# Fp16 high halves of groups 1 and 2 made by ScalarE, and the steps of every engine placed anew

### What does this kernel compute?

```python
x = x + _L0_conv_ref(_ln_c(x), ...)          # "ab": norm a; projection, B/C/dt state mixing, norm, W_out
t = t + _L0_ffn_ref(_ln_t(t), ...)           # norm b; gate, 8 experts, hidden 128
x = x + _L1_conv_ref(_ln_c(x), ...)          # "cd": norm c; squares pooled over 3 x 3, x / sqrt(pool)
t = t + _L1_ffn_ref(_ln_t(t), ...)           # norm d; gate, 8 experts, hidden 256

def _ln_t(v, eps=1e-05):
    m = jnp.mean(v, axis=-1, keepdims=True)
    s = jnp.var(v, axis=-1, keepdims=True)
    return (v - m) / jnp.sqrt(s + eps)
...
dA = dt * A
KV = jnp.einsum('bls,blhp->bhsp', B_ssm, V * dA[..., None])
y = jnp.einsum('bls,bhsp->blhp', C_ssm, KV) + V * D_param[None, None, :, None]
```

### What was edited?

For groups 1 and 2 (`SHARED`) ScalarE makes the high fp16 part of norms `a` and `b` (steps `high_a`, `high_b`) and of `G2` (step `mixer`). The low part of norm `b` is a step `low_b` of VectorE's own, for every group. Nearly all steps of all engines stand at other half slots, the stores of the output 8 slots later, and the shifts of `cd` of groups 6 and 7 differ.

```diff
--- before.py
+++ after.py
@@ -56,30 +56,30 @@
 DEPTH = 2
 NO_FINAL = (-1, -1, -1, -1)
 PE_AT = dict(
-    ab=dict(turn_a=3.5, proj0=4.5, proj1=5.5, proj2=7.5, state=17, mixer=19.5, y0=21.5, y1=22.5, y_sums=23.5,
-           mix_out=26, turn_b=35, gate=38.5, send=42.5),
-    cd=dict(turn_c=14.5, pool0=16, turn_u=23, turn_d=27.5, gate=28.5, send=31),
-    final=(14.5, 15.5, 24.5, 26.5))
+    ab=dict(turn_a=3, proj0=5, proj1=6.5, proj2=7.5, state=16.5, mixer=19.5, y0=21, y1=22, y_sums=23.5,
+           mix_out=25.5, turn_b=35, gate=38.5, send=42.5),
+    cd=dict(turn_c=14.5, pool0=15.5, turn_u=22.5, turn_d=27.5, gate=28.5, send=31.5),
+    final=(13.5, 14.5, 23, 26))
 ACT_AT = dict(
-    ab=dict(sums_a=-16, turn_a=2.5, proj0=4, proj1=5.5, proj2=7, decay=10.5, y0=20.5, y1=21.5, sums_b=27, turn_b=37,
-           top2=39.5, send=41.5),
-    cd=dict(sums_c=9.5, turn_c=14.5, norms=20.5, sums_d=23, turn_d=27, top2=29, send=31.5),
+    ab=dict(sums_a=-17.5, high_a=-1.5, turn_a=3, proj0=4.5, proj1=5.5, proj2=6.5, decay=10.5, mixer=20, y0=20.5,
+           y1=21.5, sums_b=27.5, high_b=31.5, turn_b=36.5, top2=39.5, send=41.5),
+    cd=dict(sums_c=9.5, turn_c=14.5, norms=20.5, sums_d=23, turn_d=27, top2=29.5, send=30.5),
     final=NO_FINAL)
 DVE_AT = dict(
-    ab=dict(centre_a=-18, sums_a=-14.5, norm_a=-5.5, decay=8.5, values=13.5, state=17, mixer=20, y_sums=23.5,
-           mix_out=26.5, centre_b=27, sums_b=29.5, norm_b=32, top2=40, weights=41.5),
-    cd=dict(centre_c=8, sums_c=11, norm_c=12.5, pool0=17, pool1=18, pool2=18, pool3=19.5, turn_u=24, centre_d=24,
-           sums_d=24.5, norm_d=25, top2=28.5, weights=28.5),
-    final=(14, 14.5, 25, 27.5))
+    ab=dict(centre_a=-18, sums_a=-11, norm_a=-5, decay=8.5, values=14, state=17, mixer=20, y_sums=23.5, mix_out=26,
+           centre_b=26.5, sums_b=28.5, norm_b=31.5, low_b=33.5, top2=39, weights=41),
+    cd=dict(centre_c=8.5, sums_c=10, norm_c=12.5, pool0=15, pool1=16, pool2=17.5, pool3=19, turn_u=22.5,
+           centre_d=22.5, sums_d=23.5, norm_d=25.5, top2=30, weights=30.5),
+    final=(13.5, 14, 23, 26))
 POOL_AT = dict(
-    ab=dict(sums_a=-11, norm_a=-7.5, state=22.5, y_sums=22.5, sums_b=30),
-    cd=dict(sums_c=9, norm_c=13, scale=20, sums_d=24.5),
+    ab=dict(sums_a=-13.5, norm_a=-5, state=18.5, y_sums=24, sums_b=31.5),
+    cd=dict(sums_c=9, norm_c=10, scale=21.5, sums_d=24.5),
     final=NO_FINAL)
 SP_AT = dict(
-    ab=dict(decay=-18, send=29.5),
-    cd=dict(send=26.5, piece1=46.5, piece2=39, piece3=44.5),
+    ab=dict(decay=1.5, send=28.5),
+    cd=dict(send=21, piece1=34.5, piece2=35, piece3=31.5),
     final=NO_FINAL)
-STORE_AT = 34.5
+STORE_AT = 42.5
 AB_LEAD = 40.5
 
 
@@ -91,8 +91,9 @@
     return moe_start(1, g - 1) + E * CHUNKS[1]
 
 
+SHARED = (1, 2)
 AB_SHIFT = (0, 0, 0, 0, 0, 0, 0, 0)
-CD_SHIFT = (0, 0, 0, 0, 0, 0, 0.5, -2.5)
+CD_SHIFT = (0, 0, 0, 0, 0, 0, 0, -2)
 CD_LEAD = 1
 
 
@@ -596,6 +597,16 @@
             def ab(g, k):
                 if k == "sums_a":
                     squares("a", g)
+                elif k in ("high_a", "high_b"):
+                    if g in SHARED:
+                        L = k[-1]
+                        act.wait_ge(ln_v[L].sem, ln_v[L].at(g, 4))
+                        nc.scalar.activation(parts(L)[0], LN[L]["n"][:, :, :], ACT.Copy).then_inc(ln_v[L].sem, 1)
+                elif k == "mixer":
+                    if g in SHARED:
+                        act.wait_ge(gmix.sem, gmix.at(g))
+                        nc.scalar.activation(G2[:, 0, :, :].rearrange("p m n -> p (m n)"), a_bank(k, g)[:, :], ACT.Copy)\
+                            .then_inc(gmixS.sem, 1)
                 elif k == "turn_a":
                     evacuate_T("a", g, sA16, xTa[:, :])
                 elif k in ("proj0", "proj1", "proj2"):
@@ -977,12 +988,17 @@
                     return
                 v.tensor_tensor(d["n"][:, :, :], d["c"][:, :, :], per_tile(stat[L][:, 3, :], d["w"]), ALU.mult)\
                     .then_inc(ln_v[L].sem, 1)
-                dve.wait_ge(ln_v[L].sem, ln_v[L].at(g, 4))
-                v.tensor_copy(parts(L)[0], d["n"][:, :, :]).then_inc(ln_v[L].sem, 1)
-                if L in "bd":
-                    hi, lo = parts(L)
-                    dve.wait_ge(ln_v[L].sem, ln_v[L].at(g, 5))
-                    v.tensor_tensor(lo, d["n"][:, :, :], hi, ALU.subtract).then_inc(ln_lo[L].sem, 1)
+                if L == "d" or g not in SHARED:
+                    dve.wait_ge(ln_v[L].sem, ln_v[L].at(g, 4))
+                if L == "d" or g not in SHARED:
+                    v.tensor_copy(parts(L)[0], d["n"][:, :, :]).then_inc(ln_v[L].sem, 1)
+                if L == "d":
+                    low_half(L, g)
+
+            def low_half(L, g):
+                hi, lo = parts(L)
+                dve.wait_ge(ln_v[L].sem, ln_v[L].at(g, 5))
+                v.tensor_tensor(lo, LN[L]["n"][:, :, :], hi, ALU.subtract).then_inc(ln_lo[L].sem, 1)
 
             def top2(l, g, ps):
 
@@ -1094,8 +1110,9 @@
                                            op0=ALU.add, op1=ALU.add).then_inc(kvC.sem, 1)
                 elif k == "mixer":
                     hi, lo = (G2[:, s, :, :].rearrange("p m n -> p (m n)") for s in range(2))
-                    dve.wait_ge(gmix.sem, gmix.at(g))
-                    v.tensor_copy(hi, sA[:, :]).then_inc(gmixS.sem, 1)
+                    if g not in SHARED:
+                        dve.wait_ge(gmix.sem, gmix.at(g))
+                        v.tensor_copy(hi, sA[:, :]).then_inc(gmixS.sem, 1)
                     dve.wait_ge(gmixS.sem, gmixS.at(g, 1))
                     v.tensor_tensor(lo, sA[:, :], hi, ALU.subtract).then_inc(gmixS.sem, 1)
                     if g == 0:
@@ -1124,6 +1141,8 @@
                     square_sum("b", g)
                 elif k == "norm_b":
                     normalise("b", g, [])
+                elif k == "low_b":
+                    low_half("b", g)
                 elif k == "top2":
                     top2(0, g, sA)
                 elif k == "weights":
```

### Where does the old version spend its time?

How to read it: one execution, slowest core, us unless ns; L and a number is a source line. 1 busy time by engine, 2 the same in 40 slices (tenths; PEclk the granted TensorE clock), 3 DMA queues, 4 the chain that set the end, 5 groups by cost and what they waited for, 6 DMA issues and landing times.

```text
span 525.1 us, 12027 instructions
## 1 busy us (share of the span) xinstructions
PE 457.0 (87%) x4722; PEld 234.3 (45%) x4722; DVE 400.9 (76%) x848; ACT 362.7 (69%) x445; POOL 250.5 (48%) x217
## 2 busy tenths in 40 slices
PE   0467958854999999999999999999998989999995
PEld 0454434432455445544554455445444444444342
DVE  6767487899699969997899878897988676675332
ACT  2236447534787978897789869886788677777751
POOL 3322364381474375736483457343835453624314
PEclk9999968975999999999999999999999999999999
DMA  7000801600580058203830174007600760330341
GB/s 263 1 22 4 181 1 39 147 2 1 132 198 18 1 123 184 63 2 83 198 69 21 33 189 107 22 3 165 162 21 1 165 161 22 85 81 1 91 93 41
DMA packets 17303, 41.99 MB, mean 80 GB/s; under 512 B 2656, under 2 KB 7904, under 8 KB 17120
## 3 DMA queue, kind: packets, MB, share of 16 engines
q1 hardware_dynamic: 16608, 39.13, 30.9%
q0 software_dynamic: 640, 2.10, 1.3%
HBM read 38.60 MB, written 2.62 MB: 78 GB/s over the span
## 4 chain that ended last, share of the span: by engine, by line
PE 44%; DVE 26%; ACT 14%; issue 8%; DMA 3%; POOL 3%; SPq 0%; POOLq 0%; DVEq 0%; ACTq 0%
PE hP L846 18%; PE yP L865 16%; ACT H L684 5%; PE sA L698 5%; ACT L684 3%; ACT L573 3%; PE sC L698 2%; DMA WB<-w_scratch 2%; DVE YW L1201 2%; DVE xcen L957 2%; DVE nacc L1157 1%; DMA w_scratch<-wTs 1%; DVE ACC L1201 1%; POOL stat_b L492 1%; ACT nacc L653 1%
## 5 line engine op out<-in xcount | busy, mean ns | idle before, releaser
L684 ACT ACTIVATE H<-hP,K 128x1024 f32<-128x1024 f32 x192 | 210.0, 1112 | 49.5 <-PE hP L846 48.9
L846 PE MATMUL hP<-xT,w 128*64 128x512 f16 x1536 | 203.8, 388 | 4.8 <-ACT H L684 4.7
L865 PE MATMUL yP<-H,w 128*64 128x512 f32 x768 | 197.6, 595 | 5.4 <-DVE YW L1201 4.4
L550 POOL TENSOR_TENSOR ACC<-ACC,YW 128x512 f32<-128x512 f32 x96 | 128.9, 1359 | 84.6 <-DVE YW L1201 84.6
L846 PEld LDWEIGHTS hP<-xT,w 128*64 128x64 f16 x1536 | 84.4, 112 | 125.3 <-issue 63.4
L1201 DVE SCALAR_TENSOR_TENSOR YW<-yP,K,WB 128x512 f32<-128x512 f32 x96 | 70.3, 744 | 24.0 <-PE yP L865 20.3
L865 PEld LDWEIGHTS yP<-H,w 128*64 128x64 f32 x768 | 50.4, 137 | 33.2 <-issue 10.9
L1201 DVE SCALAR_TENSOR_TENSOR ACC<-yP,K,WB 128x512 f32<-128x512 f32 x32 | 23.5, 747 | 33.1 <-DMA WB<-w_scratch 19.0
L1157 DVE SCALAR_TENSOR_TENSOR nacc<-PAD,K,nacc 128x528 f32<-128x528 f32 x56 | 44.9, 803 | 1.4
L515 POOL TENSOR_TENSOR stat_n<-stat_n,neg_half 128x8 f32<-128x8 f32 x8 | 13.2, 1647 | 56.5 <-DVE stat_n L1105 56.5
L573 ACT ACT_TABLE_LOAD x21 | 26.9, 1283 | 7.8 <-DVE nacc L1157 4.3
(11 more groups left out here) (153 smaller groups left out, 621.1 us busy)
## 6 DMA issues: line engine op xcount, KB each, us to landing
WB<-w_scratch SPq DMA_DIRECT2D x128, 256.0 KB, 5.4
X<-in_x SPq DMA_DIRECT2D x8, 256.0 KB, 5.3
out<-X POOLq DMA_DIRECT2D x8, 256.0 KB, 2.8
WB<-in_m_W SPq DMA_DIRECT2D x1, 1024.0 KB, 9.2
WB<-in_m_W SPq DMA_DIRECT2D x1, 512.0 KB, 6.4
w<-in_m_W SPq DMA_DIRECT2D x1, 512.0 KB, 9.8
w_scratch<-wTs SPq DMA_DIRECT2D x16, 32.0 KB, 2.1
K<-in_consts SPq DMA_DIRECT2D x1, 453.5 KB, 7.0
```

The costliest lines, as they stand in the source:

```text
L550: pool.tensor_tensor(ACC[ACC_OF[m]][:, cols], ACC[ACC_OF[m]][:, cols], YW[:, u % 4, :], ALU.add).then_inc(summed, 1)
L684: nc.scalar.activation(H[:, s % RING, :], hP[s % 2][:, :], ACT.Gelu, bias=b1[l][:, e * ch + c:e * ch + c + 1], scale=1.0 / WS)\
L846: mm = nc.tensor.matmul(hP[s % 2][b * C:(b + 1) * C, hf * HALF:(hf + 1) * HALF], w1[l][:, sp, w, b * C:(b + 1) * C], xT[l][g % 2][:, hf * ...
L865: mm = nc.tensor.matmul(yP[hf][a * C:(a + 1) * C, :], w2[l][:, (2 * j + a) * ch + c, :], H[:, (2 * ch * j + 2 * c + a) % RING, hf * HALF:( ...
```

### How fast was the old version?

| what | value |
|---|---|
| time, median of 3 runs | 528.07 us |
| the profiled execution's own time | 526.9 us |
| its span | 525.1 us |
| TensorE (PE) busy | 457.0 us, 87% |
| VectorE (DVE) busy | 400.9 us, 76% |
| ScalarE (ACT) busy | 362.7 us, 69% |
| GpSimd (POOL) busy | 250.5 us, 48% |
| share of the ending chain | PE 44%, DVE 26%, ACT 14%, issue 8% |

### What happened to the run time?

New time over old: 0.9956, so close to no change.

The changed kernel takes 525.79 us (median of 6 runs, 524.97 to 526.19), the kernel before 527.88 us (median of 6, 527.37 to 529.21). The ratio is 0.9956, with a 95% interval of 0.9942 to 0.9971: 2.3 us faster. The profiled execution of after took 526.12 us, its span is 524.3 us.

The account below looks back on a forecast made before the run. VectorE was taken to bound the filling and TensorE the kernel from 157 us on. 528.1 us less 3.1 for casts removed, plus 0.5 for waits, new places counted as zero, gave 525.5 us, range 521.5 to 529.3.

Parts of the forecast that it names:

- the term that it counted as zero: All queues: the new places of steps, perhaps a microsecond either way in the filling, little in the filled stretch; counted zero.
- six casts taken off VectorE save their 3.1 us: Filling, groups 1 and 2: two norm casts and one image-matrix cast leave VectorE, 1.57 us a group, 3.1 us in all.
- the stretches where VectorE was busy 11.5 to 11.8 of 13 us: Filling, at 65, 105 and 118 us: VectorE bounds there, TensorE being busy only 6.2 to 7.4 us.
- ScalarE is busy only 5 of 13 us: Same stretches of the filling: ScalarE, busy about 5 of 13 us, has room for the six copies.
- 0.5 us lost by waits for ScalarE: VectorE's low parts now wait for ScalarE's copy where they followed VectorE's own cast; estimated 0.5 us lost.
- worth 2.6 us: Net gain forecast for the copies: 3.1 us of casts saved, less 0.5 us lost.
- take away no work: New places remove no work; with 0.8 of 53 us idle in the filled stretch, they give or cost little.
- The strongest way to the other side: In-order queues: one badly placed step stalls an engine 0.5 us in each of eight groups, 529.8 us; slower outcome's chance 0.15.

Follow-up runs that it names:

- two mixtures of the tables: Changed kernel, old places for the last groups: 531.35 us; kernel before without copies, new places for the last groups, SyncE's new places for every group: 533.28 us.
- a third: Kernel before, without ScalarE's copies, new places for the last groups only, SyncE's old and new tables mixed too: 544.87 us, ratio 1.0319.

### Why the time was right and its reason wrong

**The time.** 525.5 us was forecast and 525.79 measured, with faster by over 0.3% as the likeliest outcome. That was luck. The sum had a gain of 3.1 us that doesn't exist, and the term that it counted as zero is the whole of the gain.

**The main cause.** The kernel is faster because the steps stand at other places in the queues. With the new places and all casts back on VectorE it took 524.77 us where the kernel before took 528.49 (ratio 0.9932, interval 0.9910 to 0.9954), at least as much as the full change gives (525.79, ratio 0.9956). With ScalarE's copies alone, at the old places, it took 528.85 us (ratio 1.0008, interval 0.9992 to 1.0024).

**The step that failed: six casts taken off VectorE save their 3.1 us, "nearly all of it inside the stretch where VectorE bounds".** The durations were right (0.44 and 0.69 us). But of the six casts only two, those of norm b at 75.23 and 118.20 us, lie in the stretches where VectorE was busy 11.5 to 11.8 of 13 us; the others are at 22.56, 49.98, 52.26 and 88.53 us in the trace of before. There VectorE soon waited for something that a missing cast doesn't bring sooner: 1.10 us and 1.85 us for TensorE's products behind the casts at 22.56 and 49.98, and 3.73 us for the weights' DMA behind the low half that follows the cast at 88.53. So with two casts less ahead of it, the low half of group 1's image matrices started at 53.09 us in the changed kernel and at 52.99 before. On norm b, which is on the chain of waits, VectorE's next step needs the result that moved, and ScalarE's copy takes 0.63 us where the cast took 0.43.

That ScalarE is busy only 5 of 13 us says how much it can take, not what then stands behind it in its queue. The copy of norm b of group 2 waited there for VectorE, ahead of a pass that TensorE's next gate needed, and TensorE waited 2.00 us for that pass instead of 1.20. The Trainium skill, "Perfetto Trace Analysis", section "Optimizing Scalar/DVE Operations", says that where VectorE is saturated, moving some work to ScalarE may make sense. Here VectorE was busy 11.5 to 11.8 of 13 us in the stretches meant, and the move alone brought nothing (528.85 us against 528.49).

**The term mis-sized: 0.5 us lost by waits for ScalarE.** In the changed kernel VectorE waits 4.4 us ahead of the low half of the image matrices and 0.6 us ahead of that of norm b; with the copies at the old places 6.3 and 1.4 us. Much of that is time in which it waited before too, so these sums aren't the loss. The copies as a whole were to be worth 2.6 us; they gave nothing at the old places, and at the new places they cost 1.0 us by the medians (525.79 with, 524.77 without), 1.3 us by the ratios and 1.4 to 1.5 us by the traces. That loss is complete when the experts of layer 0 start on group 2, at 131.72 us instead of 130.21, and 0.8 us of it is the wait for the pass behind the copy of norm b. No run moved one copy alone.

**The step left out: the draining.** The prediction held that new places "take away no work" and so give little in the filled stretch, and counted them as zero. That held for the filled stretch (the experts of layer 0 start on group 6 within 0.1 us of before when the copies are left out) but the end has a third part, the draining, which the prediction never priced. There TensorE was idle 7.2 of 150 us before and 4.5 after; the busy digits of the page had shown it, with two 8s among the nines near the end. In the trace of the new places without copies the last gelu comes 2.7 us earlier than before. The two profiled executions took 524.26 and 526.90 us, 2.6 us apart, so that is all of their difference; the medians, 524.77 and 528.49, are 3.7 us apart because before's profiled execution was 1 to 1.6 us quicker than its medians. Single traces also differ by about 1 us in the filling: two kernels whose steps are the same that far started the experts of layer 0 on group 1 at 82.93 and 81.89 us.

**What the places do.** Two families carry it. The pooling now stands ahead of the block's first scaling, and fills the time in which VectorE waited for the weights' DMA (19.0 us of such waits before, 7.6 after); with pooling alone put back the kernel took 532.05 us, and TensorE waited 3.0 us instead of 0.2 for VectorE's scaling in the draining. Centring and sums of norms b and d start earlier on VectorE; with the steps of these norms alone put back it took 532.92 us, and TensorE waited 4.8 us instead of 1.6 for gelus. Both are slower than the kernel before, and both also lose 2.8 to 3.4 us while the pipeline is full, so they show that the new places depend on one another and name a wait each, and they don't size a share of the gain. With the sends and the store put back it took 524.32 us, no slower than 524.77. Which single step of a family matters wasn't tried, and by what way the norms' places delay a gelu is not shown.

**The strongest way to the other side: one badly placed step stalls an engine once a group, 529.8 us.** By its own terms (0.5 us in each of eight groups, less 2.6) the sum is 529.5. It didn't come in that size in the changed kernel. But its example, a ScalarE copy in front of a pass that TensorE waits for, is what cost 0.8 us once. And it is real for other placings: both families put back, and two mixtures of the tables (531.35 and 533.28 us), ended on that side, and in a third one step of SyncE's queue ahead of another held VectorE for 11.7 us (544.87 us).

### What carries over to other kernels?

Before moving an operation to an idler engine, look at what its old engine does next: if it soon waits for something else, or for the moved result, the move only changes busy time into waiting. Then look at what stands behind the operation in the new engine's queue, since that now waits for its input too. Where a result comes by a slow DMA, put independent work ahead of its first use rather than behind it. Price filling, full stretch and draining apart, and compare traces by the starts of the same blocks: here TensorE's idle time fell by 2.7 us between 350 and 500 of 525 us, and the reason had been sought before 131 us.

### What did the runs show of the hardware beyond that?

VectorE's busy time rose by 11.7 us with less work in its queue, and the instructions that grew are ones that GpSimd's steps overlap. The 56 sums of the pooling (`nacc` from `nacc`, 128x528) took 44.9 us before and 50.8 after: those that no GpSimd step overlaps took 0.77 us in both, the others 0.88 us on average before (17 of them) and 1.18 after (19). The normalising of norm c (two instructions of 128x256) took 0.76 us for both in the filling of before, when GpSimd had just finished:

```profile
86.54 0.76 DVE L973 TENSOR_TENSOR xnrm<-xcen,stat_c 128x256 f32<-128x256 f32 x2 [0.34 <-POOL stat_c L492]
```

With the new places and all casts on VectorE two GpSimd steps lie beside them:

```profile
85.42 1.09 POOL L530 TENSOR_TENSOR X2b<-X,K 128x512 f32<-128x512 f32 x1
85.49 2.71 DVE L984 TENSOR_TENSOR xnrm<-xcen,stat_c 128x256 f32<-128x256 f32 x2 [0.38 <-POOL stat_c L493]
86.47 1.45 POOL L512 TENSOR_TENSOR X0b<-X,out_bias 128x512 f32<-128x512 f32 x1
```

The pair takes 2.71 us. Its first instruction takes 1.30 us and ends 0.3 us after GpSimd's first step does (86.79 and 86.51), and the pair ends 0.3 us after GpSimd's second step (85.49 + 2.71 = 88.20; 86.47 + 1.45 = 87.92). The Trainium skill, "SBUF — State Buffer", section "Who interferes with whom", says that a VectorE instruction with two inputs in SBUF contends with a GpSimd instruction that reads SBUF, and that the order of issue decides which of the two is blocked. The trace agrees: each VectorE instruction here outlasts the GpSimd step that was issued before it. No run here moved the GpSimd steps alone, so what this costs the kernel is open.
